# A two-layer Perceiver block on one core: the softmax shift of self-attention made by TensorE in PSUM

## Chip, cores and metric

One core of a Trainium2 chip runs the whole program as one launch. The metric is the device time in microseconds, the median of several runs. Engines: PE is TensorE (PEld its weight loads), DVE VectorE, ACT ScalarE, POOL GpSimd, SP SyncE.

## The reference

Latents `x` (32 batches x 64 tokens x 512) pass through six layers, each added to `x`: a cross-attention on a context of 128 tokens (16 heads of 96), a causal self-attention (32 heads of 16, with biases), a feed-forward layer with a gate, a second cross-attention (32 heads of 128, 4 key heads), a second causal self-attention with rotary embedding (32 query heads of 16 on 8 key heads), and a feed-forward layer with ternary weights and a GELU. What the change touches is in both self-attentions:

```python
scores = einsum('bhqd,bhkd->bhqk', q, k) / sqrt(16)
scores = where(causal, scores, -inf)
att = softmax(scores, axis=-1)          # exp(s - max) / sum
out = einsum('bhqk,bhkd->bhqd', att, v)
```

## The kernel before, in words

Every product of TensorE is made of three bf16 matmuls (high x high, high x low, low x high), so each operand is kept as a high and a low bf16 half: ScalarE writes the high half out of PSUM, VectorE subtracts it to get the low half (`fill` steps).

The work is staged: first cross-attention (with its four key heads in turn), first self-attention `A0`, feed-forward `F0`, second cross-attention, second self-attention `A1`, and a tail. Each engine plays one and the same list of slots, written out by hand, and does in each entry only its own part. The entries of an engine run strictly in the order of the list, and semaphores join the engines.

A self-attention stage has 8 groups of 4 batches. A group has 4 units (`UNITS`), one batch of 64 tokens each, with all 32 heads of it: 128 partitions (two heads of 64 queries) by 16 x 64 scores. There is one slot for each unit. The list of the slot is made by `self_slot` (lines 477 to 504), that of the three slots ahead of the stage by `self_rest` (lines 541 to 552). In slot u of a group the entries stand in this order:

1. a `fill`: a projection (query, key or value) for a later group;
2. in slots 1 and 3 `out`, the output product of a tile of two batches; in slots 0 and 2 `pve`, the evacuation of the probability-value product;
3. `top` of unit u+2: ScalarE writes the high half of the normalised probabilities (L1135), POOL the low half (L977), SP issues the transposing DMA (L866);
4. `scores` of unit u+3: TensorE writes the mask with an identity matmul (L1638, four of 128x256) and 48 small matmuls (L1644) into four PSUM banks, `self_ps`, of which there is one set; VectorE takes the negated row maxima (L1338) and adds them to the scores while it moves them to SBUF (L1343, the shift); ScalarE's exponential (L1129) works in place in SBUF;
5. a second `fill` in some slots: in `A0` in slots 0 and 2, in `A1` in all four;
6. `pv` of unit u: the probability-value matmuls (L1661);
7. `sum` of unit u+3: VectorE's row sums (L1348) and reciprocals (L1350), then POOL's multiplication (L973);
8. in `A1`, `low` (slots 2, 3 and 0): VectorE's low halves of the rotated queries (L1331) or keys (L1328).

Behind these stand, in some slots, the row statistics of the next layer norm (L1230 to L1239), and the splits of the next stage's weights (L381).

In `A1` the second fill of slots 2, 3 and 0 is a rotary one. TensorE turns the halves of the heads with a permutation matmul (L1620), VectorE multiplies with the sines (L1302) and sets a marker (L1306), POOL adds the cosine part (L969), and only then ScalarE can write the high halves (L1125 for queries, two instructions; L1122 for keys). The second fill of slot 1 is the second value projection (ScalarE L1114, VectorE L1321).

TensorE may begin the scores of unit n+1 when unit n is shifted:

```python
pe.wait_ge(sm["shifted"], t0["shifted"] + U * UNITS + n)
```

The probabilities `sc` in SBUF are double-buffered, the PSUM tile is not.

## Time and profile before

| what | value |
|---|---|
| median of 3 runs | 2995.85 us (2995.51 to 3001.57) |
| profiled execution | 3002.26 us, its span 3000.4 us |
| PE busy | 2649.3 us (88%) |
| PEld busy | 1901.3 us (63%) |
| DVE busy | 1614.2 us (54%) |
| ACT busy | 1486.9 us (50%) |
| POOL busy | 1537.5 us (51%) |
| L1343 (the shift) | 64 instructions, 78.4 us |

The busy times are shares of the whole span; stages differ. A row of a timeline reads: start (us from the span's start), length (us), engine, line, operation, output <- input, count, and in brackets the engine's idle time ahead of it and what ended that. A row of groups reads: line, engine, operation, shapes, count | busy us, mean ns | idle us before, with what ended it. Matmul records overlap one another, as their ends are modelled.

### The profile page before, as it was taken

The page shows a single profiled execution, that of the slowest core. Times are in us where ns is not written, and L with a number is a line of the kernel's source. Part 1 is how long each engine was busy: PE and PEld are TensorE (multiplying, and loading weights), DVE is VectorE, ACT ScalarE, POOL GpSimd, SP SyncE. Part 2 cuts the span into 40 slices and gives each one's busy share as a digit, 9 for nine tenths or more (in the row PEclk, how much of TensorE's full clock was granted, in tenths as well). Part 3 has the DMA queues.
Part 4 walks back from the last instruction along what each step waited for, and adds up shares of the span by engine and source line. Part 5 has one row for each costly group of instructions (what it writes and reads, how often), then busy time and mean ns, then how long its engine had stood idle before and what let it go on. Part 6 is the DMA issues. An engine that isn't in the chain of part 4 may idle for free.

```text
span 3000.4 us, 67983 instructions
## 1 busy us (share of the span) xinstructions
PE 2649.3 (88%) x26904; PEld 1901.3 (63%) x27058; DVE 1614.2 (54%) x2880; ACT 1486.9 (50%) x3654; POOL 1537.5 (51%) x1468
## 2 busy tenths in 40 slices
PE   4999999988888879998999999999999999957765
PEld 3777777777655556665776677676776676534442
DVE  3554444445678875664334433434334444568887
ACT  3665565555444442334555555545555555434346
POOL 3665555556555555555444444444444555545553
PEclk9999999999999999999999999999999999978777
DMA  6665544557545652333343434343434345433332
GB/s 199 146 146 111 128 116 116 122 129 149 137 84 116 128 114 81 92 96 76 86 116 84 109 83 116 89 109 82 116 85 112 76 113 127 94 71 89 63 67 71
DMA packets 628811, 318.26 MB, mean 106 GB/s; under 512 B 537348, under 2 KB 545412, under 8 KB 628488
## 3 DMA queue, kind: packets, MB, share of 16 engines
q1 hardware_dynamic: 628488, 313.82, 45.3%
q8 instruction: 220, 3.60, 0.5%
q14 instruction: 103, 0.84, 0.1%
HBM read 158.54 MB, written 25.17 MB: 61 GB/s over the span
## 4 chain that ended last, share of the span: by engine, by line
PE 63%; DVE 17%; ACT 6%; issue 5%; POOL 4%; DMA 3%; SPq 1%; ACTq 0%; DVEq 0%
PE bank L1491 57%; PE bank L1567 6%; DMA arena<-arena 2%; DVE arena L1343 2%; DVE arena L1338 2%; DVE arena L1348 2%; POOL arena L937 2%; DVE arena L381 1%; DVE arena L1321 1%; ACT arena L367 1%; DVE arena L1331 1%; ACT arena L1129 1%; ACT arena L1041 1%; ACT arena L1125 1%; ACT arena L1064 1%
## 5 line engine op out<-in xcount | busy, mean ns | idle before, releaser
L1491 PE MATMUL bank<-arena 128*128 128x512 bf16 (+6 forms) x9271 | 1276.0, 294 | 52.5 <-DVE arena L381 30.7
L1491 PEld LDWEIGHTS bank<-arena 128*128 128x128 bf16 (+2 forms) x9408 | 758.1, 100 | 514.3 <-issue 70.5
L1491 PE MATMUL bank<-xg,arena 128*128 128x256 bf16 (+1 forms) x7584 | 922.5, 280 | 70.2 <-DMA xg<-xn_scratch 35.9
L1491 PEld LDWEIGHTS bank<-xg,arena 128*128 128x128 bf16 (+1 forms) x7584 | 782.3, 107 | 171.1 <-issue 57.5
L942 POOL TENSOR_TENSOR arena<-arena 128x384 f32<-128x384 f32 (+1 forms) x256 | 308.3, 1204 | 513.2 <-DVE arena L1266 513.1
L937 POOL TENSOR_TENSOR arena<-arena 128x512 bf16<-128x512 f32 x256 | 305.6, 1195 | 423.3 <-ACT arena L1041 423.3
L1056 ACT ACTIVATE arena<-bank 128x512 bf16<-128x512 f32 (+3 forms) x384 | 211.5, 551 | 544.2 <-PE bank L1491 543.6
L1258 DVE TENSOR_TENSOR arena<-bank,arena 128x512 bf16<-128x512 f32 (+2 forms) x256 | 171.8, 672 | 395.2 <-ACT arena L1056 395.0
L1064 ACT ACTIVATE arena<-bank,arena 128x192 f32<-128x192 f32 x768 | 312.6, 419 | 77.8 <-DVE arena L1262 75.8
L1567 PE MATMUL bank<-arena 128*96 128x256 bf16 (+1 forms) x1280 | 254.5, 330 | 41.8 <-DMA arena<-arena 32.6
L1276 DVE TENSOR_TENSOR X<-bank,X 128x512 f32<-128x512 f32 x128 | 88.4, 691 | 341.9 <-PE bank L1491 341.9
L1077 ACT ACTIVATE arena<-bank 96x256 bf16<-96x256 f32 (+1 forms) x256 | 125.2, 489 | 281.7 <-PE bank L1567 281.6
L949 POOL TENSOR_TENSOR arena<-arena 128x256 bf16<-128x256 f32 (+1 forms) x256 | 233.8, 913 | 0.0
L973 POOL TENSOR_TENSOR arena<-arena 128x1024 f32<-128x1024 f32 x64 | 127.7, 1995 | 166.3 <-DVE arena L1350 166.3
L1567 PEld LDWEIGHTS bank<-arena 128*96 128x96 bf16 (+1 forms) x1280 | 131.8, 111 | 125.3 <-DMA arena<-arena 37.5
L1262 DVE TENSOR_REDUCE arena<-bank 128x2 f32<-128x384 f32 (+1 forms) x256 | 190.9, 746 | 0.1
L1271 DVE TENSOR_TENSOR arena<-bank,arena 96x256 bf16<-96x256 f32 (+1 forms) x256 | 141.7, 553 | 79.9 <-ACT arena L1077 73.3
L1073 ACT ACTIVATE arena<-arena 128x384 bf16<-128x384 f32 (+1 forms) x256 | 172.7, 675 | 15.2 <-POOL arena L942 15.2
L977 POOL TENSOR_TENSOR arena<-arena 128x1024 bf16<-128x1024 f32 x64 | 137.2, 2144 | 60.3 <-ACT arena L1135 60.3
L1041 ACT ACTIVATE arena<-arena 128x512 bf16<-128x512 f32 x256 | 158.2, 621 | 0.2 <-DMA arena<-in_ctxT 0.2
L1491 PE MATMUL bank<-arena,xg 128*128 128x128 bf16 (+3 forms) x2097 | 151.3, 227 | 6.7 <-DVE arena L1372 4.3
L1064 ACT ACTIVATION_READ_ACCUMULATOR arena<-bank,arena 128x1 f32 x768 | 156.6, 204 | 0.0
(132 smaller groups left out, 2593.8 us busy)
## 6 DMA issues: line engine op xcount, KB each, us to landing
arena<-in_ctxT SPq DMA_DIRECT2D x256, 256.0 KB, 3.5
xg<-xn_scratch SPq DMA_DIRECT2D x176, 256.0 KB, 3.5
xn_scratch<-arena SPq DMA_DIRECT2D x80, 256.0 KB, 3.0
wstage<-in_L_xattn_Wq SPq DMA_DIRECT2D x8, 1024.0 KB
wstage<-in_L_xattn_Wo SPq DMA_DIRECT2D x8, 1024.0 KB
arena<-arena SPq DMA_TRANSPOSE x320, 3.7
X<-in_x SPq DMA_DIRECT2D x4, 1024.0 KB, 10.7
out_x<-X SPq DMA_DIRECT2D x16, 256.0 KB, 2.0
```

What stands on the lines that cost most here:

```text
L937: pool.tensor_tensor(xb[c].cT[:, par, LO, n, :], xb[c].cstage[:, par, n, :], xb[c].cT[:, par, HI, n, :], ALU.subtract).then_inc(sm["ctx_ok ...
L942: pool.tensor_tensor(probs[:, n % 2], probs[:, n % 2], rinv[:, n % 2, 0:c.pairs].unsqueeze(2).to_broadcast([P, c.pairs, KEYS]), ALU.mult). ...
L949: pool.tensor_tensor(both[:, :, KEYS + L:2 * KEYS], p32[:, :, 0:S], both[:, :, 0:S], ALU.subtract).then_inc(sm["plo_ok"], 1)
L1041: act.activation(xb[c].cT[:, par, HI, n, :], xb[c].cstage[:, par, n, :], ACT.Copy).then_inc(sm["ctx_hi"], 1)
L1056: e = act.activation(dst, src, ACT.Copy, scale=c.scale if kind in ("kc", "kl") else 1.0)
L1064: e = act.activation(xb[c].probs[:, n % 2, j, :], score_view(c, n)[:, j // 2, j % 2, :], ACT.Exp, bias=negmax[:, n % 2, j:j + 1], scale=1. ...
L1073: act.activation(xb[c].xpb[:, n % 2, :, 0:KEYS], xb[c].probs[:, n % 2], ACT.Copy).then_inc(sm["top_ok"], 1)
L1258: e = dve.tensor_tensor(lo, src, hi, ALU.subtract)
L1262: dve.tensor_reduce(negmax[:, n % 2, 0:c.pairs].rearrange("p (s j) -> p s j", j=2), score_view(c, n), AX.X, ALU.max, negate=True).then_inc ...
L1271: dve.tensor_tensor(at[LO], pv_ps[0:c.hd, 0:c.nh * L].rearrange("p (h t) -> p h t", h=c.nh), at[HI], ALU.subtract).then_inc(sm["pv_free"], 1)
L1491: mm = pe.matmul(ps, stat(s), mov(m), start=first and n == 0, stop=last and n == 2, skip_group_check=True)
L1567: mm = pe.matmul(pv_ps[0:hd, 0:m], stat, turned[:, :, chunk, :], start=i == 0, stop=i == 4, skip_group_check=True)
```

## The change

VectorE no longer shifts the scores. After the maxima it makes a bf16 copy of the 16 negated maxima of each row (high half) and the difference (low half), both in a new small buffer `smb`. TensorE gets a new entry `shift`: eight matmuls of the identity with these halves, broadcast over the 64 keys, accumulate onto the scores in PSUM. ScalarE's exponential stands under `shift` too, reads PSUM and writes the SBUF buffer; the wait for a free SBUF buffer (`plo_ok`) goes to it. TensorE may begin the next unit's scores when the exponential is done. In a slot the `shift` entry stands behind the second fill and `pv`, ahead of `sum`; in the three slots ahead of the stage behind the first fill. The other edits of `self_slot` leave the order as it was.

```diff
+        smb = sb("smb", [P, 2, 2, HEADS], BF16)
...
             put("scores", u + 3)
             for n, ahead in fills[u][1:]:
                 put("fill", n, ahead)
             put("pv", u)
+            put("shift", u + 3)
             put("sum", u + 3)
...
-            return [put(("scores", 0, 0), *f[0], ("sum", 0, 0), *sum(f[1:half], [])),
-                    put(("scores", 1, 0), ("top", 0, 0), *f[half], ("sum", 1, 0), *sum(f[half + 1:], [])),
-                    put(("scores", 2, 0), ("top", 1, 0), ("sum", 2, 0))]
+            return [put(("scores", 0, 0), *f[0], ("shift", 0, 0), ("sum", 0, 0), *sum(f[1:half], [])),
+                    put(("scores", 1, 0), ("top", 0, 0), *f[half], ("shift", 1, 0), ("sum", 1, 0), *sum(f[half + 1:], [])),
+                    put(("scores", 2, 0), ("top", 1, 0), ("shift", 2, 0), ("sum", 2, 0))]
...
-                    elif what == "scores":
+                    elif what == "shift":
                         act.wait_ge(sm["shifted"], t0["shifted"] + U * UNITS + (n + 1))
-                        act.activation(sc[:, n % 2], sc[:, n % 2], ACT.Exp, scale=HD ** -0.5).then_inc(sm["exp_ok"], 1)
+                        if not (isinstance(U, int) and U == 0 and n < 2):
+                            act.wait_ge(sm["plo_ok"], t0["plo_ok"] + U * UNITS + (n - 1))
+                        act.activation(sc[:, n % 2].rearrange("p (r c) k -> p r (c k)", r=KC), self_ps, ACT.Exp, scale=HD ** -0.5).then_inc(sm["exp_ok"], 1)
...
                         dve.tensor_reduce(smax[:, n % 2], groups, AX.X, ALU.max, negate=True).then_inc(sm["nmax"], 1)
 
+                        if not (isinstance(U, int) and U == 0 and n < 2):
+                            dve.wait_ge(sm["shifted"], t0["shifted"] + U * UNITS + (n - 1))
                         dve.wait_ge(sm["nmax"], t0["nmax"] + U * UNITS + (n + 1))
-                        if not (isinstance(U, int) and U == 0 and n < 2):
-                            dve.wait_ge(sm["plo_ok"], t0["plo_ok"] + U * UNITS + (n - 1))
-                        dve.tensor_tensor(sc[:, n % 2].rearrange("p (r c) k -> p r c k", r=KC), groups,
-                                          smax[:, n % 2].rearrange("p (r c) -> p r c", r=KC).unsqueeze(3).to_broadcast([P, KC, KC, L]),
-                                          ALU.add).then_inc(sm["shifted"], 1)
+                        dve.tensor_copy(smb[:, n % 2, HI], smax[:, n % 2]).then_inc(sm["nb_hi"], 1)
+                        dve.wait_ge(sm["nb_hi"], t0["nb_hi"] + U * UNITS + (n + 1))
+                        dve.tensor_tensor(smb[:, n % 2, LO], smax[:, n % 2], smb[:, n % 2, HI], ALU.subtract).then_inc(sm["nb_ok"], 1)
...
-                        pe.wait_ge(sm["shifted"], t0["shifted"] + U * UNITS + n)
+                        pe.wait_ge(sm["exp_ok"], t0["exp_ok"] + U * UNITS + n)
...
+                    elif what == "shift":
+
+                        pe.wait_ge(sm["nb_ok"], t0["nb_ok"] + U * UNITS + (n + 1))
+                        for part in (HI, LO):
+                            for r in range(KC):
+                                mm = pe.matmul(self_ps[:, r, :].rearrange("p (c k) -> p c k", k=L), identb[:, :],
+                                               smb[:, n % 2, part, r * KC:(r + 1) * KC].unsqueeze(2).to_broadcast([P, KC, L]),
+                                               start=False, stop=part == LO, skip_group_check=True)
+                        mm.then_inc(sm["shifted"], 1)
```

## Rows read from the trace of the kernel before

**Rows 1.** Busy time of each engine in two stretches: the two self-attention stages.

```profile
core 0: us, PE busy (x) PEld busy (x) DVE busy (x) ACT busy (x) POOL busy (x), PEclk, DMA share, GB/s
822.00:1104.00 282.00, 230.56 (x4155) 156.31 (x4174) 224.74 (x321) 135.68 (x206) 156.10 (x91) 0.93 0.54 107
2663.00:2930.00 267.00, 181.56 (x3532) 117.02 (x3550) 216.50 (x340) 107.96 (x175) 145.69 (x95) 0.78 0.36 76
```

**Rows 2.** Timeline of VectorE: row maxima, 24 slots apart and 20 slots apart.

```profile
870.05 1.21 DVE L1338 TENSOR_REDUCE arena<-bank 128x16 f32<-128x1024 f32 x1
...
1082.54 1.22 DVE L1338 TENSOR_REDUCE arena<-bank 128x16 f32<-128x1024 f32 x1
...
2704.27 1.22 DVE L1338 TENSOR_REDUCE arena<-bank 128x16 f32<-128x1024 f32 x1
...
2900.45 1.22 DVE L1338 TENSOR_REDUCE arena<-bank 128x16 f32<-128x1024 f32 x1 [0.27 <-PE bank L1644]
```

**Rows 3.** Groups of instructions, by shape, 816 to 1106 us (first self-attention stage).

```profile
L1343 DVE TENSOR_TENSOR arena<-bank,arena 128x1024 f32<-128x1024 f32 x32 | 39.2, 1224 | 1.1
L1348 DVE TENSOR_REDUCE arena<-arena 128x16 f32<-128x1024 f32 x32 | 38.9, 1215 | 19.1 <-ACT arena L1129 19.1
...
L1129 ACT ACTIVATE arena<-arena 128x1024 f32<-128x1024 f32 x32 | 33.8, 1057 | 76.0 <-DVE arena L1343 76.0
...
L1638 PE MATMUL bank<-maskb,identb 128*128 128x256 bf16 x128 | 20.5, 286 | 21.5 <-DVE arena L1343 20.0 <-DVE arena L1315 1.5
...
L1026 ACT ACTIVATE xr<-xn 128x512 bf16<-128x512 f32 x14 | 8.6, 616 | 1.2 <-DVE xn L1239 1.2
L1138 ACT ACTIVATE arena<-bank 128x512 bf16<-128x512 f32 x14 | 8.3, 592 | 0.2
...
L1350 DVE RECIPROCAL arena<-arena 128x16 f32<-128x16 f32 x32 | 8.1, 253 | 1.1
...
L381 DVE TENSOR_TENSOR arena<-wstage,arena 128x32 bf16<-128x32 f32 x1 | 0.1, 128 | 0.0
```

**Rows 4.** Timeline of TensorE in the first self-attention stage.

```profile
877.92 1.49 PE L1491 MATMUL bank<-xg,arena 128*128 128x256 bf16 x12
...
880.66 0.27 PE L1613 MATMUL bank<-row,arena 128*128 128x256 bf16 x1
...
890.08 2.75 PE L1491 MATMUL bank<-arena 128*128 128x512 bf16 x12
...
892.88 0.60 PE L1638 MATMUL bank<-maskb,identb 128*128 128x256 bf16 x4
...
893.89 0.56 PE L1661 MATMUL bank<-arena 128*32 128x64 bf16 x48
...
918.77 0.93 PE L1638 MATMUL bank<-maskb,identb 128*128 128x256 bf16 x4 [2.50 <-DVE arena L1343]
```

**Rows 5.** Timeline of VectorE, ScalarE and POOL in one slot with a rotary fill.

```profile
2794.88 2.13 POOL L977 TENSOR_TENSOR arena<-arena 128x1024 bf16<-128x1024 f32 x1 [0.66 <-ACT arena L1135]
...
2795.17 1.22 DVE L1343 TENSOR_TENSOR arena<-bank,arena 128x1024 f32<-128x1024 f32 x1
2796.31 0.68 DVE L1302 TENSOR_TENSOR arena<-bank,consts 128x512 f32<-128x512 f32 x1
...
2797.20 1.27 POOL L969 TENSOR_TENSOR arena<-arena 128x512 f32<-128x512 f32 x1 [0.19 <-DVE credit L1306]
...
2798.50 1.33 ACT L1125 ACTIVATE arena<-arena,emask 128x512 bf16<-128x512 f32 x2 [1.02 <-POOL arena L969]
...
2799.87 2.34 DVE L1331 SCALAR_TENSOR_TENSOR arena<-arena,emask 128x512 bf16<-128x512 f32 x2 [0.85 <-ACT arena L1125]
```

**Rows 6.** Groups of instructions, by shape, 2660 to 2930 us (second self-attention stage).

```profile
L1331 DVE SCALAR_TENSOR_TENSOR arena<-arena,emask 128x512 bf16<-128x512 f32 x24 | 27.5, 1185 | 10.8 <-ACT arena L1125 10.8
...
L969 POOL TENSOR_TENSOR arena<-arena 128x256 f32<-128x256 f32 x7 | 5.1, 726 | 6.9 <-DVE credit L1306 6.9
...
L1122 ACT ACTIVATE arena<-arena 128x256 bf16<-128x256 f32 x7 | 2.9, 417 | 3.2 <-POOL arena L969 3.2
```

**Rows 7.** Waits, 2660 to 2930 us: who waited for whom, total us, times, longest.

```profile
DVE arena L1321 <- ACT arena L1114: 15.9, 7, 2.3
```

More of the change, by code:

```diff
@@ L293, in build @@
                  "ctx_ok proj_full proj_hi proj_free s_full nmax nbias_ok exp_ok rinv_ok p_ok t_full t_hi "
-                 "t_free pv_full pv_hi pv_free o_full o_free bias_in shifted summed top_ok plo_ok wo_in bq_in bk_in pt_go xg_go lo_go bias_lo bz_ok "
+                 "t_free pv_full pv_hi pv_free o_full o_free bias_in nb_hi nb_ok shifted summed top_ok plo_ok wo_in bq_in bk_in pt_go xg_go lo_go bias_lo bz_ok "
                  "rope_ok rope_lo zero_ok rot_ok h_hi h_ok gate_ok sh_ok y_stat y_mv y_var y_rstd y_n y_g y_b "
@@ L329, in build @@
                 f, j = NG * c.nf, NG * UNITS
-                counts(c, proj_full=f, proj_hi=f, proj_free=f, s_full=j, nmax=j, summed=j, shifted=j,
+                counts(c, proj_full=f, proj_hi=f, proj_free=f, s_full=j, nmax=j, nb_hi=j, nb_ok=j, summed=j, shifted=j,
                        exp_ok=j, rinv_ok=j, p_ok=j, top_ok=j, plo_ok=j, pt=j,
@@ L491, in self_slot @@
                 put("xg", 0, 2)
+            t = U * GT + (u + 1) // 2 - (2 if u % 2 else 1)
             put("fill", *fills[u][0])
-            t = U * GT + (u + 1) // 2 - (2 if u % 2 else 1)
-            if t >= 0:
-                order.append((c, "out" if u % 2 else "pve", t % GT, t // GT, t // GT % 2, 0, 0))
+            if u % 2 and t >= 0:
+                order.append((c, "out", t % GT, t // GT, t // GT % 2, 0, 0))
+            if u % 2 == 0 and t >= 0:
+                order.append((c, "pve", t % GT, t // GT, t // GT % 2, 0, 0))
             put("top", u + 2)
```

## The prediction

> **What bounds the kernel now.** I read the busy time by stretch first. The change touches only the two self-attention stages, about 822 to 1104 us and 2663 to 2930 us; in both VectorE is the engine to watch, busy 224.7 of 282 us (80%) and 216.5 of 267 us (81%). TensorE stands beside it in the first (230.6 us, though its pipelined records run past the start of the next work) and well below it in the second (181.6 us, at a granted clock of 0.78) [rows 1]. Everywhere else nothing is edited.
>
> Next the starts of the row maximum (L1338), one per unit of 64 tokens, so one per slot of the handwritten order. In the first stage 24 slots take 1082.54 - 870.05 = 212.5 us, 8.85 us each; in the second 20 slots take 2900.45 - 2704.27 = 196.2 us, 9.81 each [rows 2]. These are the periods that the change has to beat.
>
> Then the groups of the first stage: the shift (L1343) is 1224 ns of VectorE per unit, and ScalarE's exponential waits for it, 76.0 us over 32 units [rows 3]. A saving on VectorE counts only if what VectorE waits for, the exponential ahead of the sum (L1348), does not get later by as much.
>
> **What goes and what comes on VectorE.** Out: 64 shifts x 1224 ns = 78.3 us. In: 64 copies and 64 subtractions of 128x16. The nearest rows are 128 ns (a subtraction of 128x32, L381) and 253 ns (a reciprocal of 128x16, L1350) [rows 3]; I take 150 ns each and 50 ns of hand-over, 0.35 us a unit, with 0.26 and 0.55 as ends. VectorE is relieved of 0.87 us a unit (0.67 to 0.96), 56 us in all.
>
> The Trainium skill, "VectorE: DVE Perf Modes", the section on the TRN2 errata, says that each instruction with an SBUF source pays a fixed latency, so small tiles pay most for their size. With its measured fixed term of about 150 cycles each small one would be an estimate of 173 ns and the relief 0.83 us; that speaks against the change, but moves the sum by 3 us only.
>
> **What comes on TensorE.** Eight matmuls of 128x256 with the identity. The four mask matmuls have the same shape: at the full clock the scores' next part starts 0.53 us after them, at the lower one they take 0.93 us [rows 4]. So eight are 1.07 us at full and about 1.85 us at the lower clock (bounds 1.0 and 1.9). The innermost broadcast is a read that no row shows; I price it like the mask's.
>
> **The exponential** reads PSUM instead of SBUF. Of two 128x512 ScalarE copies the one from PSUM takes 592 ns, the one from SBUF 616 [rows 3]; I keep 1057 ns, with 0.05 us less as the other end.
>
> **What moves.** (a) The PSUM tile of the scores is single. Before, it was free for the next unit's scores after max and shift. Now it is held through max, copy, subtraction, eight matmuls and the exponential. (b) On TensorE the shift stands behind the slot's later fill and the probability-value matmuls, and ahead of the next slot's fill and output product, which until now ran ahead while VectorE worked. It waits there for VectorE, and everything behind it waits too. (c) On ScalarE the exponential now stands behind the evacuation of the slot's later fill. No transfer is added; SP's transposes and POOL's normalisation follow the exponential as before, only later. ScalarE's moved wait for a freed buffer is two units old and costs nothing.
>
> **First self-attention stage.** From the timeline at full clock [rows 4]: a projection fill is 877.92 to 880.93 less the overlapped tail, 2.85 us; an output product 890.08 to 892.88, 2.8 us; mask and scores 892.88 to 893.89, 1.0 us; probability-value 0.5 us. I walk TensorE from the end of one shift to the next.
> Slots with a second fill (two of four): 2.85 + 1.0 + 2.85 + 0.5 + 1.07 = 8.3 us; VectorE has its maxima ready by then (sum 1.22, reciprocal 0.25, rows 0.8, a fill's low half up to 1.7, 0.69, 1.21, 0.35 = 6.2 us behind the previous exponential, which ends 1.1 us after the shift; the small pieces here and below are means of the same view of groups as rows 3).
> Slots with an output product: 2.8 + 2.8 + 1.0 = 6.6, then TensorE has 0.5 us of work and stands until VectorE has done 1.21 + 0.35 and two semaphores 0.1: 8.3, then 1.07: 9.4 us.
> Mean 8.85 us, which is what the stage has now, but at full clock; it ran at 0.93 [rows 1], and 7.5 of the 8.85 us are TensorE's, so 9.4 us: **+0.5 us a slot, +16 us for 32 slots**. Ends: 0 (full clock and VectorE's weight splits hidden) and +34.
> So VectorE's 28 us here come back as waiting: TensorE's chain is now the bound and VectorE idles for the exponential.
>
> **Second self-attention stage.** Here (c) decides. In a slot with a rotary fill the trace has [rows 5]: shift 2795.17, VectorE's sine product (L1302) 2796.31, POOL's addition (L969) 2797.20 for 1.27, ScalarE's two query writes (L1125) 2798.50 for 1.33, and beside them, right behind the shift, the exponential (1057 ns [rows 3]) and the sum; then the low halves (L1331, 2.34) from 2799.87. From the end of the maximum to the end of the low halves: 2795.14 to 2802.21 = 7.07 us. After: 0.35 + 0.74 (sine product and its marker) + 1.4 (addition) + 1.35 (query writes) + 1.1 (exponential, now behind them) = 4.95, then sum and reciprocal 1.5 and low halves 2.35: 8.8 us. **+1.75 us in each of 12 such slots** (24 low-half instructions of such a width, two a slot [rows 6]), +21. In the six where POOL is still at the previous unit's low half (L977 runs from 2794.88 to 2797.01 in [rows 5]) the saved shift is not even used: +0.8 each, +5. In the seven slots with the key's rotary fill (POOL's addition 0.73 and ScalarE's write 0.42 us in place of 1.27 and 1.33 [rows 6]) the same walk gives 3.3 us to the end of the exponential, where it was 2.4: +0.9, +6.
> Seven slots with a second value fill gain: VectorE waited 2.3 us each for ScalarE to write the high half behind the exponential (15.9 us in 7 waits [rows 7]); that now overlaps: 6.15 becomes 4.5 us, -1.65 each, -12. Sum of these: +20 us.
> Then (b): in every second slot TensorE has the output product between the shift and the scores. In the value slots it has, from [rows 4], half a fill's time (12 matmuls, 1.43), 2.8 and 1.0 us at full clock and up to 1.8 times that at the lower one, behind the 1.4 us or more of the shift: the scores end 6.6 to 11 us after the previous maxima, where VectorE is ready at about 7.4 (2.9 to the end of the exponential, then 1.5 + 0.4 + 0.8 + 1.15 + 0.69), and this stage's clock of 0.78 is a mixture of both levels: +1.5 us x 8, and +0.5 x 8 in the other such slots: +16. Six slots without a second fill pay shift and semaphores at the lower clock against 1.22: +4. **Second stage +40 us**; ends +18 (TensorE never late) and +66 (always at the lower clock, POOL limiting in all twelve).
>
> Sum: +16 + 40 = **+56 us** on the profiled execution: 3002.3 to 3058. The three runs have a median of 2995.85, 6.4 lower, so I forecast 3052 us.
>
> The Trainium skill, "Perfetto Trace Analysis", section "Matmuls", says that independent groups should rotate through PSUM banks, so that one's evacuation overlaps the next one's matmuls. The wait of the mask matmuls for the shift, 20.0 us in the first stage [rows 3], is that cost now, and by this rule holding the one score tile longer makes it grow, as the walk has it.
>
> **Rivals.**
> Faster: VectorE stays the bound and all else hides in its time. For: 80% busy, and 0.87 us of each slot is taken from it. Price: 64 x 0.87 = -56 us, 2940 us. It decides where the scores are back before VectorE asks for them and the exponential before VectorE has done its fill; in [rows 5] the exponential misses that by over 2 us, and it needs TensorE to fit 8.3 us of work into 8 us. Chance 0.11.
> Even: the first stage as forecast, but in the second the chain over POOL and ScalarE lies in VectorE's other work, and 16 saved microseconds cancel the 16. 2990 to 3002 us. Chance 0.05.
> Slower by far: TensorE, which now stands at the shift in every slot, is granted the lower clock more. At 0.80 in place of 0.93 the first stage's 7.5 us a slot become 1.2 us longer, +38, and the second stage reaches its upper end, +66: with the 16 that is +120, 3116 us. For: the second stage, with more waits, has 0.78. Against: eight matmuls a slot fill some of the idle time. Chance 0.10.
> That the shift is not moved cannot be: the instruction on VectorE is gone.
>
> **Numbers.** Forecast case 0.74, rivals 0.11, 0.05, 0.10. The range takes in both ends of the forecast (3014 and 3096) and part of the clock rival: 3010 to 3105. A measurement tells about 0.2%, 6 us. Faster 0.12, same 0.04, slower 0.84.
>
> **What would show it.** Starts of L1338 9.4 us apart in the first stage and 11 in the second; VectorE's idle time ahead of the sum up from 19.1 us [rows 3] to over 60 in the first stage; mask matmuls waiting for the exponential; in rotary slots the exponential starting right at the end of L1125; new small VectorE instructions near 150 ns; shift matmuls in 1.1 us. Wrong if VectorE waits no longer for the exponential than now, or if its maxima start under 8.5 us apart.

## The result, and the profile after

The changed kernel takes 3080.76 us (median of 4 runs, 3080.09 to 3081.34) against 2996.64 us for the kernel before on the same chip: a ratio of 1.0276, with a 95% interval of 1.0263 to 1.029, so **84 us slower**. Forecast were 3052 us, in a range of 3010 to 3105. The profiled execution has a span of 3079.6 us, 79.2 more than before.

Line numbers shift in the kernel after. The maxima are L1344, the new copy L1349, the new subtraction L1351, the shift matmuls L1660, the exponential L1135, the sum L1354; L1118 and L1327 write a value fill's high and low halves, L1129 and L1337 those of the rotated queries. POOL's multiplication is L977, its low half of the probabilities L981, its rotary addition L973.

First the page's busy times of the kernel after (us, share of the span, instructions):

```profile
PE 2720.4 (88%) x27570; PEld 1953.9 (63%) x27570; DVE 1604.5 (52%) x2944; ACT 1487.2 (48%) x3654; POOL 1540.2 (50%) x1468
```

VectorE lost 64 shifts, 78.4 us, and its busy time fell by 9.7. Forecast were about 56. That is the first sign that something new on VectorE is not small. (The 128 small instructions take 57.7 us in all, and the rotated queries' low halves 43.0 in place of 35.0.)

The stretches of the two self-attention stages of the kernel after; columns as in [rows 1] (window, length, busy us of PE, PEld, DVE, ACT, POOL, granted clock, DMA share, GB/s):

```profile
816.00:1124.00 308.00, 248.21 (x4354) 174.10 (x4352) 212.50 (x349) 135.90 (x205) 150.73 (x89) 0.97 0.47 98
2660.00:3003.00 343.00, 230.49 (x4007) 154.04 (x4006) 232.64 (x391) 115.63 (x188) 161.85 (x101) 0.78 0.32 63
```

The clock is 0.97 and 0.78, where it was 0.93 and 0.78 [rows 1]: it did not fall. From the first to the last maximum of a stage it is 816.0 to 1124.2 and 2656.7 to 3001.7 us in this profile, 308.1 and 345.0 us; before it was 277.4 and 298.7. So the stages hold 30.7 and 46.3 of the 79 us. The first maximum comes 5.9 us earlier than before, and the stretch between the stages, which the change does not touch, is 6.6 us longer (1532.5 against 1525.9); why is not known.

Groups of the first stage after, 820 to 1122 us (columns as in [rows 3]):

```profile
L1354 DVE TENSOR_REDUCE arena<-arena 128x16 f32<-128x1024 f32 x31 | 37.8, 1220 | 55.4 <-ACT arena L1135 55.4
...
L1660 PE MATMUL bank<-smb,identb 128*128 128x256 bf16 x240 | 34.4, 289 | 50.7 <-DVE smb L1351 50.7
...
L1135 ACT ACTIVATE arena<-bank 128x1024 f32<-128x1024 f32 x31 | 31.7, 1023 | 91.2 <-PE bank L1660 91.2
...
L1351 DVE TENSOR_TENSOR smb<-arena,smb 128x16 bf16<-128x16 f32 x30 | 12.8, 426 | 1.2 <-DVE smb L1349 0.2
L1349 DVE CAST smb<-arena 128x16 bf16<-128x16 f32 x30 | 12.0, 400 | 3.0
```

VectorE's wait ahead of the sum has gone from 19.1 us [rows 3] to 55.4; it is a circle: the sum waits for the exponential, that one for the shift on TensorE (91.2), that one for VectorE's subtraction (50.7). And the two small instructions, priced at 150 ns, take 400 and 426 in the mean.

The same view of the second stage after, 2660 to 3003 us:

```profile
L1337 DVE SCALAR_TENSOR_TENSOR arena<-arena,emask 128x512 bf16<-128x512 f32 x28 | 39.3, 1445 | 7.9 <-ACT arena L1129 7.9
L1354 DVE TENSOR_REDUCE arena<-arena 128x16 f32<-128x1024 f32 x31 | 37.8, 1220 | 86.0 <-ACT arena L1135 86.0
...
L1349 DVE CAST smb<-arena 128x16 bf16<-128x16 f32 x30 | 24.4, 814 | 3.4 <-DVE arena L1344 0.5
L1327 DVE TENSOR_TENSOR arena<-bank,arena 64x128 bf16<-64x128 f32 x56 | 16.0, 287 | 0.8 <-ACT arena L1118 0.2
...
L1351 DVE TENSOR_TENSOR smb<-arena,smb 128x16 bf16<-128x16 f32 x30 | 5.3, 175 | 1.0
```

A look into two rotary slots shows both things at once (timeline of the kernel after, from 2756.83 us; columns as in [rows 4]):

```profile
2756.83 2.12 POOL L981 TENSOR_TENSOR arena<-arena 128x1024 bf16<-128x1024 f32 x1 [0.66 <-ACT arena L1141]
2757.68 1.30 DVE L1349 CAST smb<-arena 128x16 bf16<-128x16 f32 x1
...
2759.25 1.78 PE L1660 MATMUL bank<-smb,identb 128*128 128x256 bf16 x8 [2.10 <-DVE smb L1351]
...
2768.58 2.13 POOL L981 TENSOR_TENSOR arena<-arena 128x1024 bf16<-128x1024 f32 x1 [1.17 <-ACT arena L1141]
...
2769.27 1.21 DVE L1344 TENSOR_REDUCE arena<-bank 128x16 f32<-128x1024 f32 x1
2770.59 0.17 DVE L1349 CAST smb<-arena 128x16 bf16<-128x16 f32 x1
...
2773.07 1.33 ACT L1129 ACTIVATE arena<-arena,emask 128x512 bf16<-128x512 f32 x2 [4.57 <-POOL arena L973]
2774.31 1.00 ACT L1135 ACTIVATE arena<-bank 128x1024 f32<-128x1024 f32 x1
...
2775.34 1.22 DVE L1354 TENSOR_REDUCE arena<-arena 128x16 f32<-128x1024 f32 x1 [3.65 <-ACT arena L1135]
...
2776.77 2.96 DVE L1337 SCALAR_TENSOR_TENSOR arena<-arena,emask 128x512 bf16<-128x512 f32 x2
2776.93 2.25 POOL L977 TENSOR_TENSOR arena<-arena 128x1024 f32<-128x1024 f32 x1 [3.89 <-DVE arena L1356]
```

In the first slot the 16-element copy takes 1.30 us and ends at 2758.98, with POOL's L981 (2756.83 + 2.12 = 2758.95); in the second, L981 has only 0.12 us left when the copy starts (2768.58 + 2.13 = 2770.71), and the copy takes 0.17. It is so throughout: all 27 copies of over 0.3 us, and the four subtractions of that length, start while L981 runs and end 0.03 or 0.04 us behind it. And in the second slot the exponential starts where ScalarE's two query writes end, while VectorE stands for 3.65 us.

### The profile page after: what moved, and what is told of

Its sections match the earlier page's. It is cut to its first block, busy times and chain, and to the rows that moved or that the text cites. A ratio compares the mean times of both kernels' runs of the same rounds, so it can differ in the third digit from the quotient of the medians.

```text
span 3079.6 us, 69287 instructions
## 1 busy us (share of the span) xinstructions
PE 2720.4 (88%) x27570; PEld 1953.9 (63%) x27570; DVE 1604.5 (52%) x2944; ACT 1487.2 (48%) x3654; POOL 1540.2 (50%) x1468
## 4 chain that ended last, share of the span: by engine, by line
PE 67%; DVE 15%; ACT 6%; POOL 4%; issue 3%; DMA 3%; SPq 1%; DVEq 0%; ACTq 0%
PE bank L1497 58%; PE bank L1573 6%; DVE arena L1344 2%; DMA arena<-arena 2%; PE bank L1660 2%; POOL arena L941 2%; DVE arena L382 1%; DVE arena L1354 1%; DVE smb L1349 1%; DVE arena L1337 1%; ACT arena L368 1%; ACT arena L1135 1%; DVE arena L1327 1%; ACT arena L1045 1%; ACT arena L1068 1%
## 5 line engine op out<-in xcount | busy, mean ns | idle before, releaser
L1497 PE MATMUL bank<-arena 128*128 128x512 bf16 (+7 forms) x9408 | 1290.1, 295 | 39.2 <-DVE arena L382 28.5
L1497 PEld LDWEIGHTS bank<-arena 128*128 128x128 bf16 (+2 forms) x9408 | 756.8, 100 | 506.3 <-issue 57.3
L1497 PE MATMUL bank<-xg,arena 128*128 128x256 bf16 (+1 forms) x7584 | 916.9, 279 | 62.9 <-DMA xg<-xn_scratch 36.5
L1497 PEld LDWEIGHTS bank<-xg,arena 128*128 128x128 bf16 (+1 forms) x7584 | 783.4, 107 | 161.0 <-issue 58.1
L977 POOL TENSOR_TENSOR arena<-arena 128x1024 f32<-128x1024 f32 x64 | 129.6, 2025 | 265.8 <-DVE arena L1356 265.8
L1660 PE MATMUL bank<-smb,identb 128*128 128x256 bf16 x512 | 88.6, 331 | 121.2 <-DVE smb L1351 121.2
L981 POOL TENSOR_TENSOR arena<-arena 128x1024 bf16<-128x1024 f32 x64 | 137.9, 2155 | 43.8 <-ACT arena L1141 43.8
L1497 PE MATMUL bank<-arena,xg 128*128 128x128 bf16 (+3 forms) x2112 | 154.8, 228 | 4.3 <-DVE arena L1378 4.3
```

Of the source, the lines that this page charges most:

```text
L1497: mm = pe.matmul(ps, stat(s), mov(m), start=first and n == 0, stop=last and n == 2, skip_group_check=True)
L1660: mm = pe.matmul(self_ps[:, r, :].rearrange("p (c k) -> p c k", k=L), identb[:, :], smb[:, n % 2, part, r * KC:(r + 1) * KC].unsqueeze(2). ...
```

## Experiments

Stage lengths below are from the first to the last maximum in one profile each. For scale: before 277.4 and 298.7 us, after 308.1 and 345.0.

### Three parts of the change alone, in the kernel before

**e1: the exponential behind the later fill, on ScalarE alone.** The shift stays on VectorE; the second part of the diff is ScalarE's branch.

```diff
             put("pv", u)
+            put("shift", u + 3)
             put("sum", u + 3)
...
-                    elif what == "scores":
+                    elif what == "shift":
```

> The kernel before, with one thing of the change alone: ScalarE's exponential stands behind the evacuation of the slot's second fill; VectorE still shifts, TensorE does nothing more. Order theory (the exponential behind the rotary chain costs the second stage most of its loss): in the 12 rotary query slots the low halves end 2.5 us later, in the 7 key slots 1.5 us, the 7 value slots gain 1.6: about +30 us in the second stage, 0 to -10 in the first; in all 3012 to 3028 us. Copy theory (the loss is VectorE's small copy held up) and matmul theory (the loss is TensorE's eight matmuls): no copy and no matmul is added, so 2997 us within 6.

2997.39 us against 2998.21: ratio 0.9995 (0.9984 to 1.0007). The even total hides two opposite results: the first stage fell to **252.6 us (-24.8)**, the second rose to **323.8 us (+25.1)**. The waits of the second stage of this kernel (who waited for whom: us in total, times, longest) have:

```profile
DVE arena L1349 <- ACT arena L1130: 66.4, 24, 4.3
```

That is VectorE's sum, which in this kernel is L1349, waiting for the exponential; before it was 14.3 us there. So step (c) of the prediction is real and costs about what it said, though not all by the wait that it named: the rotated queries' low halves take 43.0 us in this kernel, as in after, against 35.0 in the kernel before, because more of POOL's multiplication runs beside them. Up to 8 of the 25 us can be that. The gain in the first stage is no step of the prediction; it is taken up under e9.

**e2: TensorE's two waits alone.** The next unit's mask waits for the exponential instead of VectorE's shift, and TensorE stands at the entry `shift` until the maxima are there, with nothing to do behind the wait.

```diff
-                        pe.wait_ge(sm["shifted"], t0["shifted"] + U * UNITS + n)
+                        pe.wait_ge(sm["exp_ok"], t0["exp_ok"] + U * UNITS + n)
...
+                    elif what == "shift":
+                        pe.wait_ge(sm["nmax"], t0["nmax"] + U * UNITS + (n + 1))
```

> The kernel before, with the two waits of TensorE alone: it waits for the unit's maxima behind the probability-value matmuls, ahead of the next slot's work, and begins the next unit's scores only when the exponential is done. No matmul and no copy is added, VectorE still shifts. Order theory: TensorE no longer runs ahead; in slots with an output product the scores come 0.3 to 1.5 us late: +8 us in the first stage, +16 in the second, 3015 to 3030 us. Copy and matmul theories: 2997 us within 6.

3004.23 us, ratio 1.0019 (1.0008 to 1.003). First stage 286.5 us (+9.1), second 298.9 (+0.2). TensorE does stand (waits of the first stage of this kernel; L1339 is the maximum, L1492 a fill's matmuls):

```profile
PE bank L1492 <- DVE arena L1339: 47.3, 23, 8.8
```

but of those 47.3 us the stage pays 9.1, and the second stage pays nothing. The Trainium skill, "Perfetto Trace Analysis", section "Matmuls", says that independent matmul groups should rotate through PSUM banks, so that one's evacuation overlaps the next one's matmuls. The longer hold of the single tile costs 6 us of 2998 here, together with the stand at the entry `shift`. But the mask matmuls' own wait, which the prediction let grow by this rule, went: in the first stage it was 20.0 us for the shift [rows 3], and the kernel after has none for the exponential; TensorE stands at its shift instead.

**e3: TensorE's work alone.** The mask matmuls run three times over, so eight more of 128x256 per unit, with no new wait.

```diff
+                        for again in range(3):
+                            for r in range(KC):
...
-                                       start=True,
+                                       start=again == 0,
```

> The kernel before with the four mask matmuls made three times (eight more of 128x256, in the same place, no new wait; the mask's zeros and -1e30 are added again, which leaves the probabilities as they are). Matmul theory: the eight matmuls are the loss, +60 to +85 us. Order theory: TensorE has room as long as it may run ahead; the first stage comes near its bound (8.3 us of work at full clock in 8.86): +5 to +12 us, 3002 to 3009 us.

3006.24 us, ratio 1.0026 (1.0015 to 1.0037): 281.0 (+3.6) and 302.1 us (+3.4). One thing may make this price a low one. The window 2660 to 2920 us of this kernel:

```profile
2660.00:2920.00 260.00, 189.43 (x3626) 130.47 (x3626) 207.67 (x329) 105.45 (x173) 138.94 (x90) 0.86 0.37 77
```

The granted clock is 0.86 here, where the same window of the kernel before has 0.78.

So the three parts, one by one, give about -1, +6 and +8 us. Their sum is 13 and the change costs 84: the cost lies in what they do together, or in what none of them has, the small instructions.

### Edits of the kernel after

**e4: the new copy as an operation of two operands.** If a copy is held by POOL where a two-operand form is not, this frees it.

```diff
-                        dve.tensor_copy(smb[:, n % 2, HI], smax[:, n % 2])
+                        dve.tensor_tensor(smb[:, n % 2, HI], smax[:, n % 2], smax[:, n % 2], ALU.max)
```

> The kernel after, with VectorE's copy of the maxima made as a tensor_tensor maximum of the maxima with themselves (same values). In the profile of after the copy took 0.17 us alone and up to 1.3 us where POOL was at work, ending when POOL's instruction ended; the two small instructions were 0.83 us a unit in the first stage and 0.99 in the second, where I had put 0.35. Copy theory: the copy alone is held, the replacement takes 0.17 us: -0.25 x 32 and -0.64 x 32, 28 us less, 3050 to 3058 us. Order theory: part of it is slack, as the exponential in rotary slots waits for POOL anyway: 3060 to 3075 us. If the replacement, with two SBUF inputs, is held as well: 3081 us.

3075.60 us, ratio to before 1.026 (1.0242 to 1.0277). The groups of the first and the second stage of this kernel have for that line:

```profile
L1349 DVE TENSOR_TENSOR smb<-arena 128x16 bf16<-128x16 f32 x30 | 11.9, 398 | 3.0
...
L1349 DVE TENSOR_TENSOR smb<-arena 128x16 bf16<-128x16 f32 x31 | 23.6, 760 | 3.5 <-DVE arena L1344 0.5
```

398 and 760 ns, where the copy had 400 and 814. The form does not matter. The new one reads SBUF too, so this leaves open whether POOL is the cause; e13 settles it.

**e5: the exponential ahead of the second fill, in the second stage only.** TensorE's shift stays where it is.

```diff
             put("scores", u + 3)
+            if c.rope:
+                put("exp", u + 3)
```

> The kernel after, with one place changed: in the second self-attention ScalarE's exponential stands ahead of the evacuation of the second fill instead of behind it (TensorE's shift stays where it is). The move alone, made in the kernel before, cost the second stage 25 us (298.7 to 323.8 between first and last maximum) and gave 25 back in the first. Order theory: those 25 come back here, second stage 345 to about 320, 3052 to 3062 us in all. Chain theory (what counts in the kernel after is that the exponential stands behind TensorE's queue, which holds it up wherever ScalarE has it): second stage within 5 us of 345, 3076 to 3083 us.

3068.76 us (1.0244, 1.0223 to 1.0266); second stage 337.2, 7.8 less than after, not the 25 that the same order cost in e1. Its waits for ScalarE in the second stage (L1358 is the sum, L1331 the value fill's low half):

```profile
DVE arena L1358 <- ACT arena L1139: 54.2, 24, 3.0
DVE arena L1331 <- ACT arena L1122: 25.2, 8, 4.0
```

The sum waits 54.2 us instead of 86.0, but the low halves of the value fills wait 25.2 again instead of 0.2. An early exponential still has to wait for TensorE's shift, and holds up ScalarE's fills while it does.

**e6: the output product behind the next scores.** The prediction had slots 1 and 3 wait because the output product stands ahead of the scores.

```diff
-            if u % 2 and t >= 0:
-                order.append((c, "out", t % GT, t // GT, t // GT % 2, 0, 0))
...
             put("scores", u + 3)
+            if u % 2 and t >= 0:
+                order.append((c, "out", t % GT, t // GT, t // GT % 2, 0, 0))
```

> The kernel after, with the output product behind the scores instead of ahead of them in slots 1 and 3 of both stages, so that TensorE has 2.8 us of work while VectorE takes maxima and halves. In the profile of after TensorE stood 1.5 to 2.4 us at the shift in those slots. Chain theory: that standing is the first stage's loss, the slots go from 9.4 to 8.2 us: -15 to -25 us in the first stage, -5 to -20 in the second, 3040 to 3060 us. Rival (VectorE's own chain sets the period, TensorE's standing costs nothing): 3076 to 3083 us.

3084.37 us (1.0286, 1.0265 to 1.0306): first stage 305.9 (-2.2), second 352.1 (+7.1). The move alone gains nothing, but it does not clear the output product either, since it also moved the two small instructions further under POOL's L981. Together they take 35.0 us in the first stage of this kernel and 36.3 in the second, where after has 27.3 and 30.4: 7.6 and 5.9 us more of the hold that e13 removes.

**e7: e4, e5 and e6 together** (the three diffs above).

> The kernel after with three edits together: exponential first on ScalarE in the second stage, output product behind the scores, tensor_tensor maximum for the copy. If they add: 3080 - 25 - 30 - 3 = 3022 us within 15. If the two order edits mend the same waiting: 3045 us or more. Faster than the kernel before (under 2990) only if VectorE's relief of 0.87 us a unit comes through as well.

3071.23 us (1.0246, 1.0226 to 1.0266), no better than e5 alone.

**e10: the first fill's evacuation behind the maxima.** TensorE plays its fill where it was; ScalarE's high half and VectorE's low half of it come after `scores`.

```diff
-            put("fill", *fills[u][0])
+            put("pfill", *fills[u][0])      # TensorE
...
             put("scores", u + 3)
+            put("efill", *fills[u][0])      # ScalarE, VectorE, POOL
```

> The kernel after, with the evacuation of the slot's first fill (ScalarE, VectorE, POOL) moved behind the maxima and halves; TensorE's order is unchanged. Moving the output product behind the scores had mended nothing; in its trace and in that of after the chain of the first stage runs shift matmuls, next slot's first fill, ScalarE's evacuation, VectorE's low halves, maxima, copies, shift matmuls. Loop theory: since TensorE may not run ahead past its shift, that evacuation is what the maxima wait for; with the maxima ahead of it the loop is cut: first stage from 308 to 270-285 us between first and last maximum, second 345 to 325-345, 3025 to 3055 us in all. Rival (the loop that counts is exponential, sum, maxima, on VectorE): within 6 us of 3081.

3061.90 us (1.0224, 1.02 to 1.0249): first stage 291.3 (-16.8), second 346.0 (+1.0), where 270 to 285 and 325 to 345 were expected. In the chain of waits, the shares by line of the first stage after (820 to 1120 us), and below it those of this kernel (860 to 1090 us), are:

```profile
by line: PE bank L1497 23.2%; DVE arena L1344 11.6%; PE bank L1660 11.5%; DVE arena L1327 8.3%; ACT arena L1118 6.0%; issue 4.6%; DVE smb L1351 4.4%; DVE smb L1349 4.1%; DVE arena L1354 3.3%; ACT arena L1135 3.1%; DVE arena L382 3.0%; DVE a
```

```profile
by line: PE bank L1498 42.2%; PE bank L1661 8.1%; POOL arena L978 6.6%; DVE arena L1345 6.5%; DVE arena L1328 5.2%; issue 5.1%; ACT arena L1119 4.9%; PE bank L1651 4.1%; DVE arena L1355 3.7%; PE bank L1645 3.4%; ACT arena L1136 2.7%; PE ban
```

After, the stage's chain goes round: fill matmuls (L1497), ScalarE's high half (L1118), VectorE's low half (L1327), maxima (L1344), the two small ones, the shift matmuls (L1660), and again the next fill. One turn of it in the timeline of the kernel after:

```profile
900.93 1.05 PE L1660 MATMUL bank<-smb,identb 128*128 128x256 bf16 x8 [1.53 <-DVE smb L1351]
...
901.83 2.75 PE L1497 MATMUL bank<-arena,xg 128*128 128x512 bf16 x12
...
904.83 1.55 ACT L1118 ACTIVATE arena<-bank 64x256 bf16<-64x256 f32 x4 [1.26 <-PE bank L1632]
...
906.41 1.73 DVE L1327 TENSOR_TENSOR arena<-bank,arena 64x256 bf16<-64x256 f32 x4 [0.86 <-ACT arena L1118]
...
908.78 1.22 DVE L1344 TENSOR_REDUCE arena<-bank 128x16 f32<-128x1024 f32 x1
```

The scores of that unit were in PSUM at 905.71 (L1650, 905.16 + 0.55); their maxima began at 908.78, because VectorE first had the low half of a fill that TensorE, standing at its shift, could only begin at 901.83. In the waits of this stretch:

```profile
DVE arena L1327 <- ACT arena L1118: 20.9, 16, 2.8
```

Before, the same wait was 2.9 us (L1321 for L1114). With the evacuation moved, in e10, the chain is TensorE's for over half, as the prediction had it for the change itself. Not all of the 16.8 us are this link: the subtraction is no longer held in this kernel's first stage (5.6 us for 32 where it was 13.1), so up to 7.5 of them are the hold.

**e11: half the shift's matmuls.** Only the high halves of the maxima are added; the low halves are left out.

```diff
-                        for part in (HI, LO):
+                        for part in (HI,):
```

> The kernel after with the shift's four low-half matmuls left out (four of eight), so the low halves of the maxima are not added; VectorE's two small instructions stay. In the kernel before eight more matmuls of this shape cost 8 us. Loop theory: here each of them lies on the loop, so half of 1.05 to 1.8 us a unit comes back nearly whole: -0.5 to -0.8 us x 64 = -30 to -50 us. Rival (matmuls are hidden, as they were there): -4 us.

3055.85 us (1.0196, 1.0176 to 1.0216): 295.7 (-12.4) and 336.4 (-8.6). Four matmuls a unit give back 25 us of the median, 21 of them in the stages. Twice that, 50, is an estimate for eight; e3 measured 8 for eight.

**e12: e10, e5 and e4 together** (their diffs as above).

> The kernel after with three edits together: first fill's evacuation behind the maxima, in the second stage the exponential ahead of the second fill's evacuation on ScalarE, and tensor_tensor maximum for the copy. Loop theory: the first stage as in the run with the late evacuation alone, the second at 300 to 325 us (345 in after, 337 with the exponential first): 3005 to 3035 us. Below the kernel before (2998) only if the second stage falls under 299, which would make a kernel worth having with VectorE's shift in the first stage alone.

3057.30 us (1.0207, 1.0188 to 1.0227): first stage 291.5, second 338.5: e10's gain in the first stage and e5's in the second stand side by side, and the kernel is still 2% slower than before. Expected were 3005 to 3035 us, with a second stage of 300 to 325.

**e13: the maxima in PSUM.** The reduction writes them to unused columns of two PSUM banks, and the copy and the subtraction read them there. All else is the kernel after.

```diff
+        smax_ps = banks[:, 2:4, 4 * L:4 * L + 16]
...
-                        dve.tensor_copy(smb[:, n % 2, HI], smax[:, n % 2])
+                        dve.tensor_copy(smb[:, n % 2, HI], smax_ps[:, n % 2])
```

> The kernel after, with the negated maxima written to unused columns of the scores' PSUM banks, so that VectorE's copy has no SBUF input and its subtraction only one. The tensor_tensor form of the copy, with two SBUF inputs, was held behind POOL as the copy is (398 and 760 ns, against 400 and 814), so that run left the question open. Copy theory: both small instructions now take 0.15 to 0.2 us whatever POOL does; they stand on the loop of both stages, where the pair takes 0.83 and 0.99 us: -0.45 us x 32 and -0.6 x 32, 25 to 35 us less, 3046 to 3056 us. If the time that POOL holds them is slack (the loop waits for POOL elsewhere): second stage within 8 us of 345, first 10 to 15 less, 3062 to 3070 us. If PSUM makes no difference to the hold: 3081 us.

**3043.43 us, ratio 1.0143 (1.0125 to 1.016), 37 us less than after.** The two instructions in this kernel, all 64 of each (durations in ns: least, median, most):

```profile
L1350 DVE CAST smb<-bank x64: 174/175/176, 815.1 to 2965.8; 128x16 bf16<-128x16 f32 x64
```

```profile
L1352 DVE TENSOR_TENSOR smb<-bank,smb x64: 174/174/176, 815.3 to 2966.0; 128x16 bf16<-128x16 f32 x64
```

and the copy in the kernel after:

```profile
L1349 DVE CAST smb<-arena x64: 174/219/2010, 817.3 to 3003.0; 128x16 bf16<-128x16 f32 x64
```

POOL's instructions are the same in both; only where the source lies differs, and up to 2010 ns become 176 at most, also where POOL's low half is still running. The stages are 299.1 (-9.0) and 323.8 us (-21.2): 30 of the 37 us. In the first, 16 us of hold went (27.3 us of small instructions became 11.2) and 9.0 came back, so part of it had been slack. Of the other 7 us, 2.2 lie ahead of the first maximum and 4.8 between the stages, in that stretch of 1532.5 us.

One round of four slots in the first stage of this kernel, by the starts of TensorE's shift matmuls (slots 1, 2, 3, 0 and 1):

```profile
932.30 1.05 PE L1661 MATMUL bank<-smb,identb 128*128 128x256 bf16 x8 [1.54 <-DVE smb L1352]
...
941.91 1.05 PE L1661 MATMUL bank<-smb,identb 128*128 128x256 bf16 x8 [0.99 <-DVE smb L1352]
...
951.38 1.05 PE L1661 MATMUL bank<-smb,identb 128*128 128x256 bf16 x8 [1.37 <-DVE smb L1352]
...
959.55 1.05 PE L1661 MATMUL bank<-smb,identb 128*128 128x256 bf16 x8
...
969.16 1.05 PE L1661 MATMUL bank<-smb,identb 128*128 128x256 bf16 x8 [1.54 <-DVE smb L1352]
```

Slot 2 takes 9.61 us, slot 3 9.47, slot 0 8.17 and slot 1 9.61.

### The gain that e1 uncovered

**e9: the kernel before, with the exponential behind the second fill in the first self-attention only.**

```diff
+            if c.rope:
+                put("exp", u + 3)
             for n, ahead in fills[u][1:]:
                 put("fill", n, ahead)
             put("pv", u)
+            if not c.rope:
+                put("exp", u + 3)
```

> The kernel before, with ScalarE's exponential behind the second fill's evacuation in the first self-attention only (VectorE shifts, TensorE as before). With the move in both stages the first went from 277.4 to 252.6 us between first and last maximum and the second from 298.7 to 323.8. If the stages are independent: 2998 - 25 = 2973 us within 6. If the first stage's gain was the second's loss by some shift of work between them: 2998 us.

**2967.22 us (2966.01 to 2969.2), ratio 0.9894 (0.9878 to 0.9911): faster than both.** The first stage is 252.6 us, the second 298.0. VectorE's waits for ScalarE in the first stage of the kernel before, besides that ahead of the sum [rows 3]:

```profile
DVE arena L1310 <- ACT arena L1125: 17.0, 7, 3.4
DVE arena L1315 <- ACT arena L1122: 11.3, 7, 1.6
DVE arena L1321 <- ACT arena L1114: 2.9, 2, 2.6
```

L1310 and L1315 are the low halves of a query or key fill, waiting 28.3 us for the high halves that ScalarE writes only after the exponential. In e9, of VectorE's waits for ScalarE over a microsecond only two are left among fills and sum, one of 1.2 us for a value fill and the sum's:

```profile
DVE arena L1358 <- ACT arena L1139: 21.7, 23, 1.1
```

and the timeline of one slot shows why the sum does not pay for it:

```profile
924.59 1.25 ACT L1135 ACTIVATE arena<-bank,emask 128x512 bf16<-128x512 f32 x2
...
926.10 1.22 DVE L1353 TENSOR_TENSOR arena<-bank,arena 128x1024 f32<-128x1024 f32 x1
927.24 1.40 DVE L1320 SCALAR_TENSOR_TENSOR arena<-bank,emask,arena 128x512 bf16<-128x512 f32 x2
927.35 1.06 ACT L1139 ACTIVATE arena<-arena 128x1024 f32<-128x1024 f32 x1 [1.51 <-DVE arena L1353]
...
928.55 1.21 DVE L1358 TENSOR_REDUCE arena<-arena 128x16 f32<-128x1024 f32 x1
```

ScalarE writes the fill's high halves (L1135) while VectorE is still at maximum and shift, and VectorE does the low halves (L1320) while the exponential runs. Neither waits.

## Why the prediction was right or wrong

**Right: the sign, most of the mechanism and the clock.** The sum's wait went from 19.1 to 55.4 us; "over 60" was named. The maxima start 9.9 and 11.1 us apart in the mean (308.1 and 345.0 us over 31), where 9.4 and 11 were named. In rotary slots the exponential starts at the end of the query writes (L1129 there, L1125 before). The shift matmuls take 1.05 us in the first stage and up to 1.78 in the second. The exponential from PSUM takes 1023 ns, between the 1057 taken and the lower end of 1007. The clock rival did not come: 0.97 and 0.78. The faster rival fell at the point it named, VectorE's wait for the exponential. One sign did not come in the first stage: the mask matmuls do not wait for the exponential there (9.0 us in the second).

**The step that failed most: "I take 150 ns each ..., 0.35 us a unit, with 0.26 and 0.55 as ends".** The pair takes 0.83 us in the first stage and 0.99 in the second. Against the shift's 1.22 that leaves 0.39 and 0.23 us a unit, where 0.87 were forecast. By durations the excess over 0.35 is 32 x 0.48 + 32 x 0.64 = 36 us; e13, which removes it, gave back 37, of which 30 in the two stages. I had priced size and not neighbours: [rows 5] shows POOL at work right where the copies now stand. Unheld they take 174 ns; the estimate of 173 from "VectorE: DVE Perf Modes" of the Trainium skill was met within 1 ns, and was not the trouble. What was is in the Trainium skill's "SBUF — State Buffer", section "Who interferes with whom": VectorE and GpSimd share a port that one instruction locks for its whole length. It hits a VectorE copy in a two-port mode, and an operation with two SBUF sources beside GpSimd's reads, but not a reduction, nor an instruction with one SBUF source outside those modes. The runs agree with it: copy and subtraction up to 2010 and 2067 ns under POOL's L981, e4's two-source form no shorter than the copy, and 174 to 176 for both with the maxima in PSUM. A reduction beside POOL's addition (L969 in [rows 5]) keeps its length:

```profile
2797.52 1.22 DVE L1348 TENSOR_REDUCE arena<-arena 128x16 f32<-128x1024 f32 x1 [0.40 <-ACT arena L1129]
```

**First stage, +16 forecast, +30.7 measured.** e13 takes 9.0 of it away as the hold, and 21.7 are left, within the forecast's ends. The round of slots shown under e13 tells how much of the walk held. Slots 1 and 3, with an output product, take 9.61 and 9.47 us, with TensorE standing 1.54 and 1.37 at the shift: 9.4 were walked, in this way. Slot 0, with a second fill, takes 8.17 us with no stand: 8.3 were walked. Slot 2 has a second fill too and takes 9.61. Its first fill is a value fill, and "VectorE has its maxima ready by then", with a fill's low half "up to 1.7" us, left out that this low half waits for a fill which TensorE can begin only after its shift. In the whole stage VectorE waits 20.9 us for L1118, where it was 2.9, and e10, which breaks that link, gains 16.8 us, part of it hold. The walk also took the stage before as a fixed floor; e9 shows 24.8 us of it were ScalarE's order. The change has that better order too, and its cost hides behind it: against 252.6 us (e1), 299.1 us without the hold are 46 more for shift and waits.

**Second stage, +40 forecast, +46.3 measured.** (c), +20 by its parts, is confirmed in size: e1 measures +25.1. In the slot shown the end of the maximum to the end of the low halves is 2770.48 to 2779.73 = 9.25 us where 8.8 were forecast; L1337 takes 2.96 us in place of 2.34, which is more than the difference. This too is POOL. Before, such a pair took 1.41 us with POOL idle (first row below), and 2.34 where it began 0.77 us into POOL's multiplication (second row, beside L1331 in [rows 5]); now the multiplication, L977, begins 0.16 us after the pair, and more of it is left to wait out.

```profile
2604.67 1.41 DVE L1331 SCALAR_TENSOR_TENSOR arena<-arena,emask 128x512 bf16<-128x512 f32 x2 [3.08 <-ACT arena L1125]
...
2799.10 1.90 POOL L973 TENSOR_TENSOR arena<-arena 128x1024 f32<-128x1024 f32 x1 [0.63 <-DVE arena L1350]
```

The value slots gain as said: the wait of 15.9 us [rows 7] is now 0.2. **(b), "TensorE then late with the output product", +16 and +4, was not found in this form**: e2, which has the waits without the matmuls, finds 0.2 us, and e13's 323.8 us are e1's 323.8, so that 25 from ScalarE's order and 21 from the hold are the whole 46. That these split so cleanly is partly luck: e13 has no shift on VectorE and e1 has, so VectorE's relief and TensorE's shift cancel in the comparison. That TensorE's shift does cost time here is shown by e11, where half its matmuls are worth 8.6 us; how much of the 20 there is stays open. e5 shows that the 25 cannot be had back (7.8 us) with the shift on TensorE.

**The sum.** Forecast 56; measured 79 in the profiled execution, 77 of them in the two stages. The hold adds 30 there that were not in the sum. Without it, e13's 3043 us lie 9 below the 3052 forecast, so the other terms together were about right, the misses among them partly cancelling. That 3081 fell within the range is in part luck: its upper end was drawn for TensorE's lateness and clock, and took in a hold on VectorE that is not among them.

**Left open.** How e10's, e11's and e13's parts add was not tried, nor e9's order together with other edits. e6 was not run with the maxima in PSUM, so what the output product's place is worth without the hold is open. A second set of score columns in the same PSUM banks, which would end the single tile, was not tried. The price of eight shift matmuls on the circle is read off four (e11).

## What to carry to other kernels

Price a small VectorE instruction by who else is in SBUF at that moment, and keep its source in PSUM if a circle of waits turns on it: moving the source of 128 instructions of 16 columns gave 37 us. Work handed to an in-order engine costs little where the engine may run ahead, and much of its duration where a circle of waits turns on it: eight matmuls a unit cost 8 us in the first place (e3), and by the estimate from e11 some 50 in the second. And undo each reordering alone before judging a change as a whole: this one, slower by 84 us, carried a reordering worth -25 us in one stage and +25 in the other, and kept to the right stage it makes the kernel before 1.1% faster.

## What the runs showed of the hardware that was not expected

- A VectorE copy or subtraction of 128x16 from SBUF takes 174 ns alone and up to 2010 and 2067 ns beside a POOL instruction of 128x1024; the profile counts the hold as the instruction's own busy time, so no view of waits shows it. With the maxima in PSUM all 128 took 174 to 176.
- VectorE's pair of two-source low halves (L1331 before, L1337 after) takes 1.41 us with POOL idle, 2.34 where it begins 0.77 us into POOL's multiplication [rows 5], and 2.96 where the multiplication begins 0.16 us after it.
- With eight more mask matmuls a unit the granted clock of 2660 to 2920 us was 0.86 in place of 0.78 (e3).
- ScalarE's exponential of 128x1024 takes 1023 ns from PSUM and 1057 from SBUF.
